# A graph network's opening in another order: load order, first edge searches and first count blocks

## What was changed

The `W_neigh` load is issued ahead of `heads` on ScalarE's queue, and all `x` loads but the first two wait until `heads` has landed. GpSimd fetches window 0 before row 4. VectorE's `low` steps are spread otherwise between the searches, and the keys are turned after message 15 instead of 17. The first one-hot block stands ahead of more of the `low` steps, and the first four units of counts (13 products) are built between messages 20 to 24; their copies by ScalarE move too.

```diff
-LOWS_ROW = (0, 1, 2, 3, 5)
-LOWS_WINDOW = (7, 9, 11, 13, 15)
-KEYS_AT = 17
+HEADS_FIRST = 2
+LOWS_ROW = (0, 0, 1, 2, 4)
+LOWS_WINDOW = (6, 7, 8, 10, 11)
+KEYS_AT = 15
+LOWS_HOT = (13, 16, 18, 20, 22, 25)
+FIRST_HOT = 1
+EARLY_UNITS = [(0,) if p == 20 else (1,) if p == 21 else (2,) if p == 22 else (3,) if p == 23 else () for p in range(25)]
+EARLY = 4
...
             for group, tiles in enumerate(XT_GROUPS):
+                if group == HEADS_FIRST:
+                    sp.wait_ge(heads_in, 16)
...
-            for t in range(5):
+            def get_row(t):
...
-            for t in range(5):
+
+            def get_window(t):
...
+            for t in range(4):
+                get_row(t)
+            get_window(0)
+            get_row(4)
+            for t in range(1, 5):
+                get_window(t)
...
                 if tile == KEYS_AT:
                     turn_keys(0)
-            for g in range(LEAD):
+                for unit in EARLY_UNITS[tile]:
+                    for g in range(BANK_STARTS[unit], BANK_STARTS[unit] + BANKS[unit]):
+                        count(g)
+            for g in range(BANK_STARTS[EARLY], LEAD):
                 count(g)
...
+            act.dma_start(wn[:, :, :], neigh_w[0]).then_inc(wn_in, 16)
             act.dma_start(heads_i, heads.rearrange("(a r) -> a r", a=1).broadcast_to([NP, ROWS])
                           ).then_inc(heads_in, 16)
-            act.dma_start(wn[:, :, :], neigh_w[0]).then_inc(wn_in, 16)
...
                 if tile == KEYS_AT:
                     keep_keys(0)
+                for unit in EARLY_UNITS[tile]:
+                    keep_counts(unit)
             act.wait_ge(bias_in, 16)
-            for g in range(LEAD):
+            for g in range(BANK_STARTS[EARLY], LEAD):
                 counted(g)
...
             make_keys(0)
             dve.wait_ge(constants, 6)
-            for tile in range(done, KEYS_AT + 1):
-                low(0, tile)
-            done = max(done, KEYS_AT + 1)
-            for w in range(5):
-                for tile in range(done, min(NT, done + 2)):
+            for upto in LOWS_HOT:
+                for tile in range(done, upto):
                     low(0, tile)
-                done = min(NT, done + 2)
-                make_hot(w)
+                done = upto
+                if upto > KEYS_AT:
+                    make_hot(LOWS_HOT.index(upto) - FIRST_HOT)
             assert done == NT, done
             make_hot_d(0)
             make_hot(5)
```

## What the kernel has to compute

```python
def _L0_gnn_ref(features, W_self, W_neigh, bias, src, dst):
    deg = jax.ops.segment_sum(ones, dst, num_segments=n)
    inv_deg = jnp.where(deg > 0, 1.0 / jnp.maximum(deg, 1.0), 0.0)[:, None]
    h = features
    for l in range(3):
        agg = jax.ops.segment_sum(h[src], dst, num_segments=n) * inv_deg
        h = h @ W_self[l] + agg @ W_neigh[l] + bias[l]
        if l < 2:
            h = jax.nn.relu(h)
    return h

x = _layernorm(x + _L0_gnn_ref(x, L0_gnn_W_self, L0_gnn_W_neigh, L0_gnn_bias, src, dst), axis=-1)
W = jnp.zeros((d, d)).at[rows, cols].set(w_est)   # rows, cols = src, dst; w_est = edge_weight
x = _layernorm(x + x @ W, axis=-1)
```

## Baseline

| what | value |
| --- | --- |
| time, median of 3 (lowest to highest) | 673.26 us (673.2 to 674.3) |
| the profiled execution, its own time | 673.51 us |
| its span on the core | 671.7 us |
| granted TensorE clock, mean | 0.988 of full speed |
| TensorE busy | 645.0 us (96%) |
| VectorE busy | 467.4 us (70%) |
| ScalarE busy | 188.2 us (28%) |
| GpSimd busy | 37.6 us (6%) |
| TensorE's first product starts | 8.78 us |
| last message starts before, first product of the sums starts | 34.2 us, 39.85 us |

### One profiled run, no edit

The page is one execution under the profiler, slowest core; times in us unless marked ns, Lnnn a source line. Parts: engine busy times, 40 slices in busy tenths (PEclk is TensorE's granted clock), DMA queues, the critical chain, the costliest instruction groups (busy, mean ns, idle before and its releaser), DMA issues.

```text
span 671.7 us, 9657 instructions
## 1 busy us (share of the span) xinstructions
PE 645.0 (96%) x3507; PEld 410.8 (61%) x3507; DVE 467.4 (70%) x1213; ACT 188.2 (28%) x468; POOL 37.6 (6%) x52
## 2 busy tenths in 40 slices
PE   4989999999999999999999999999999999999992
PEld 3856667777777776855555555558555555555551
DVE  3789998777877774577778745555366667666665
ACT  2445555555555553411011010104211111111111
POOL 5500000000000000000000000000110010010000
PEclk9979999999999999999999999999999999999997
DMA  8200000000000102621111111115311211211100
GB/s 249 73 17 12 14 16 16 16 9 17 16 17 16 31 24 66 156 72 46 31 47 40 38 39 39 40 53 147 100 43 54 57 48 54 55 52 52 35 23 25
DMA packets 33276, 32.83 MB, mean 49 GB/s; under 512 B 3899, under 2 KB 32315, under 8 KB 33226
## 3 DMA queue, kind: packets, MB, share of 16 engines
q1 hardware_dynamic: 31736, 30.55, 16.3%
q0 software_dynamic: 1088, 1.16, 0.7%
q10 hardware_dynamic: 402, 0.47, 0.3%
HBM read 22.56 MB, written 9.60 MB: 48 GB/s over the span
## 4 chain that ended last, share of the span: by engine, by line
PE 90%; DVE 6%; DMA 1%; issue 1%; ACT 0%; ACTq 0%; POOL 0%
PE agg L527 58%; PE own L539 9%; PE agg L446 6%; PE turn L479 4%; PE own L446 4%; PE mix L479 3%; PE mix L496 3%; PE turn L488 2%; DVE hot L848 2%; DVE hot L843 1%; DMA wn<-w_neigh 1%; DMA out<-hot 0%; DVE agg_sb L879 0%; DVE messages L802 0%; DVE counts L827 0%
## 5 line engine op out<-in xcount | busy, mean ns | idle before, releaser
L527 PE MATMUL agg<-messages,counts 125*128 125x512 f16 x1875 | 491.0, 382 | 0.1
L527 PEld LDWEIGHTS agg<-messages,counts 125*128 125x128 f16 x1875 | 179.8, 98 | 177.0 <-issue 1.9
L843 DVE TENSOR_TENSOR hot<-early 128x896 f16<-128x896 f16 (+1 forms) x100 | 66.7, 667 | 32.4 <-PE mix L479 32.0
L879 DVE TENSOR_REDUCE agg_sb<-agg 125x256 f32<-125x512 f32 x75 | 51.7, 689 | 52.2 <-PE agg L527 51.7
L479 PE MATMUL turn<-hot 128*128 128x125 f16 x325 | 82.2, 259 | 4.2 <-DVE hot L848 3.2
L848 DVE TENSOR_TENSOR hot<-early 128x500 f16<-128x500 f16 (+1 forms) x200 | 76.7, 426 | 0.0
L479 PE MATMUL mix<-hot 128*128 128x125 f16 x300 | 73.8, 250 | 0.0
L692 ACT ACTIVATE feat_out<-turn,bias_t 128x125 f32<-128x125 f32 x100 | 31.1, 363 | 150.3 <-PE turn L488 150.3
L674 ACT ACTIVATE counts<-turn 125x500 f16<-125x500 f32 (+1 forms) x100 | 53.1, 531 | 52.1 <-PE turn L479 52.0
L674 ACT ACTIVATE counts<-mix 125x375 f16<-125x375 f32 x100 | 51.0, 510 | 48.3 <-PE mix L479 48.3
L539 PE MATMUL own<-ws,feat_in 128*125 128x256 f32 x208 | 53.5, 379 | 0.0
(11 more groups left out here) (119 smaller groups left out, 550.4 us busy)
## 6 DMA issues: line engine op xcount, KB each, us to landing
feat_in<-feat_t SPq DMA_DIRECT2D x100, 125.0 KB, 2.1
feat_t<-feat_out SPq DMA_DIRECT2D x50, 125.0 KB, 2.1
feat_out<-x SPq DMA_DIRECT2D x25, 125.0 KB
out<-hot SPq DMA_DIRECT2D x25, 125.0 KB
counts<-xt SPq DMA_DIRECT2D x5, 375.0 KB, 8.0
ws<-w_self SPq DMA_DIRECT2D x3, 256.0 KB, 3.3
wn<-w_neigh SPq DMA_DIRECT2D x2, 256.0 KB, 2.8
counts<-xt SPq DMA_DIRECT2D x4, 125.0 KB, 7.6
```

Source lines behind the costliest of these rows:

```text
L527: ins = nc.tensor.matmul(agg_of(layer, tile)[:, :], counts[:, tile, NP * q:NP * q + 128], messages[:, q, :], start=(q == 0), stop=(q == NT ...
L843: v.tensor_tensor(hot[:, w % 2, 0:128 * n].rearrange("p (v n) -> p v n", n=n), ramp[:, :, 0:n], key_src[:, first:first + n].unsqueeze(1).b ...
L879: step(v.tensor_reduce(agg_sb[:, :], agg_of(layer, tile)[0:NP, :].rearrange("p (q f) -> p f q", q=2), AX.X, ALU.add))
```

## Measured

New time over old: 1.0047, so close to no change.

| | before | after |
| --- | --- | --- |
| time, median of 5 (lowest to highest) | 673.70 us (673.20 to 674.76) | 676.91 us (676.12 to 677.78) |
| ratio, 95% interval | | 1.0047 (1.0032 to 1.0062) |
| the profiled execution's span | 671.7 us | 676.0 us |
| keys begin | 25.00 us | 25.66 us |
| first product of the sums | 39.85 us | 43.85 us |

The change made the kernel 3.2 us slower. The last rows of the table say where to look: the sums of layer 0 begin 4.0 us late, and that is still 3.7 us at layer 1 and 4.1 us at the last sums. Nearly all was lost in the first 44 us. The profiled execution of the changed kernel was its slowest (677.78 us), so its trace shows 4.3 us of loss in the span where the medians show 3.2.

The account below looks back on a forecast made before the run. The prediction took two opening chains, TensorE waiting for weights and VectorE for heads, with VectorE full from 34.2 to 41 us, as the bound. 673.3 - 4 (earlier sums) - 1 (clock) = 668.3 us, between 665.5 and 671.0 us.

Parts of the forecast that it names:

- The weights about 3 us earlier and heads about 1.5 us earlier: Opening loads: with two x tiles ahead instead of all, weights land about 3 us and heads about 1.5 us earlier.
- Window 0 is fetched sooner, so that the keys, begun at 25.00 us, begin about 5 us earlier: VectorE's opening: no wait for message 0 between first rows, window 0 fetched sooner, keys about 5 us earlier.
- VectorE's whole work up to 39.27 us stays some 28 us and now fills nearly all of the time from its start: VectorE before the sums: some 28 us of work, now nearly without gaps, so its end moves by about 4 us.
- TensorE keeps pace: TensorE's messages: start 3 us earlier, 13 of 30 count products done between them; 4 us won at the sums' start.
- The smaller gap should also keep some of the clock: TensorE's clock, 34.2 to 41 us and until 52 us: 3.4 us lost to it, 1 us counted as gain.
- Nothing behind is tied to absolute time: After the start of the sums: the 4 us won there reach the kernel's end.
- The way to slower that was named: Messages 2 and on: late x loads starve TensorE, six low-clock messages cost 7 us, near 675 us; slower 3%.

## Review

### Why the prediction was wrong

Forecast were 668.3 us, 5 us below the kernel before; measured were 676.91 us, 3.2 us above it. The main cause of the measured 3.2 us: the fetch of the fifth edge row ("row 4"), on which VectorE's whole later work hangs, came 1.6 us later than VectorE had reached it before (24.86 against 23.27 us), while everything around it had been moved earlier, so that it was stood for. VectorE waited 3.96 us with only ten of the `low` steps done (the steps that split off the second half of a message, after which its PSUM bank is free), TensorE waited 3.27 us for a bank that the next of them frees, and its granted clock then was 0.52 from 28 to 34 us. That the wait brought the low clock fits all runs: between 14 and 34.2 us it fell only here and with the `low` steps put back, where TensorE stood 5.24 us at a stretch; in the others no wait there was longer than 1.9 us and the clock stayed at 1.00. The sums of layer 0 began at 43.85 instead of 39.85 us, and those 4.0 us reached the last sums (658.92 against 654.84 us).

Two parts of the change make the fetch late, and only together. Before, row 4 landed at 21.9 us and had 1.4 us to spare. Window 0 ahead of row 4 moves its issue from 16.66 to 18.94 us. Holding the x loads back until heads has landed leaves the DMA engines nearly idle from 5.25 to 7.5 us and drags the bulk traffic on, so that the fetch takes 5.92 us and not the 3.3 to 3.7 us that the same fetch took at 19 us where x was not held. With either taken back alone the loss was gone: all rows fetched first, 673.28 us; x not held back, 673.17 us. With both kept, and only the bulk loads behind x moved after message 18, it was gone too: 673.09 us, the fetch in 3.49 us. And the order of the fetches put alone into the kernel before cost nothing (672.84 us). The changed kernel took 676.91 us.

Point by point:

- "The weights about 3 us earlier and heads about 1.5 us earlier" was right in kind: TensorE began at 4.75 instead of 8.78 us (4.0 us), VectorE at 6.28 instead of 7.50 us (1.2 us). The 1.2 us are what holding x back bought: without it VectorE began at 7.78 us.
- "Window 0 is fetched sooner, so that the keys, begun at 25.00 us, begin about 5 us earlier" is the step that failed. Window 0 was issued only 0.9 us sooner (17.36 against 18.24 us), because GpSimd first stood 2.94 us for VectorE's place in row 0. And here the keys did not wait for window 0: VectorE's program makes them after the place in row 4 is found, so what counted was the fetch that had been put behind it. The keys began 0.7 us later. Only with all rows fetched first did window 0 become the gate, and VectorE stood 0.76 us for it. The time from issue to landing of a row fetch stood in the trace of before (5.9 us in the median) and was left out of the sum.
- "VectorE's whole work up to 39.27 us stays some 28 us and now fills nearly all of the time from its start" was misread and failed for the same reason. The trace of before has 24.4 us of VectorE's work from 7.50 to 39.27 us; the rest was waits, 6.5 us of them for ScalarE's halves of the messages. The change did cut those to 2.2 us in the first 40 us, but put 8.6 us of waits for row fetches in their place. Even with x not held back VectorE stood 5.3 us in all for row fetches, since it now comes to each earlier than it can land. There the sums began at 38.70 us, 1.15 us earlier than before, where 4 us had been forecast.
- "TensorE keeps pace" failed. It began 4.0 us earlier, but the messages have five banks, so it can be at most five messages ahead of VectorE's `low` steps, and those stand behind VectorE's waits for DMA. It stood 1.27, 0.42 and 3.27 us for them. Putting the old, larger numbers of `low` steps back won 1.0 us by the medians, which the intervals don't tell from nothing (675.87 us): row 4 still came at 24.49 us, and TensorE stood 5.24 us for the keys instead.
- "The smaller gap should also keep some of the clock" was turned round. By the working of the forecast (what the clock lacked, times the length of the stretch, idle time included, so at most this much) it cost 0.17 x 20.2 + 0.16 x 11.0 = 5.2 us from 14 to 52 us, against 0.28 x 6.8 + 0.14 x 11.0 = 3.4 us before. Even the 1 us counted as gain is not shown: with all rows fetched first the clock stayed at 1.00 up to 110 us, the sums began 0.8 us earlier than before, and the time was the same as before within 0.2%. VectorE, 9.6 of 10 us busy at 72 to 82 us, is the likely reason.
- "Nothing behind is tied to absolute time" held for the loss, which was passed on nearly whole. It did not hold for small gains: with x not held back layer 1 began 2.3 us earlier than before (263.08 against 265.35 us), one of its messages stood 0.8 us for a feature load, and the last sums began 1.2 us earlier. In the medians, 0.3 us with an interval across zero, this can't be told from nothing.
- The way to slower that was named, x loads landing too late for the messages and near 675 us, had the right chain (TensorE starved, then low clock) and the wrong link: TensorE stood only 0.37 us for x, and 5.0 us for VectorE. Its sum also took as won 5 us that were not, and priced a message in the low clock at 2.04 us, where three of them took 1.7 us each (28.58 to 33.70 us): that its time lies near the measured one is luck.

The Trainium skill, DMA: Bandwidth & Descriptors, section on queues, rings and completion order, says that each DMA engine takes turns between the queues that have work for it, a packet at a time. That would make a small fetch wait for its share beside bulk loads; the trace agrees in direction (5.92 us beside 139 to 206 GB/s, 3.49 us beside 34 to 103), but not finely: with the order of the fetches alone changed, the first 2.75 us of the fetch ran beside 66 to 177 GB/s and it landed after 3.5 us. No run here splits the fetch into its turns, nor what it waits for the fetches ahead of it in its own queue. The Trainium skill, TensorE: Matmul & The Clock Gate, part 1, says that the array runs at 1.2 GHz after idleness and at 2.4 GHz after sustained work; the 0.52 after the wait of 3.27 us agrees; the 0.72 of the kernel before, from 34.2 to 41 us, came where TensorE was still busy 4.79 of 6.80 us.

What stays open: with the whole load order put back the kernel was 1.4 us faster than before (672.06 us, ratio 0.9979, 0.9969 to 0.9989), and with only the x loads released it was not (0.9994, 0.9983 to 1.0006). Their traces differ in VectorE's waits for row fetches (3.0 and 5.3 us), but the sums began at 39.23 and 38.70 us, so where the faster one gains is not shown.

### What to carry to other kernels

When a DMA with a latency of several microseconds stands in a chain of search and fetch, follow its issue and its landing, not the order of the work on the engines: moving the engines' work earlier can only turn hidden latency into waits (here VectorE's waits for row fetches went from nothing to 8.6 us), and a fetch put one place back in its queue can become the gate. Holding bulk loads back until a small one has landed left the DMA engines idle here and moved the bulk under later latency-critical fetches; delaying the loads that nobody needed yet took the whole loss away with one line. And where an engine frees another's buffers behind a DMA wait, the other stands as well; but freeing more of them ahead of that wait helps little when the other soon needs what the DMA feeds.

### What the runs showed of the hardware

The same 62.5 KB row fetch (125 rows of 125 int32) took from 3.3 to 7.9 us from issue to use, depending on when it ran: 3.32, 3.49 and 3.61 us for row 4 once the bulk loads were over, 6.76 us beside them at 14.85 us, 7.6 us for row 0 of the changed kernel, issued at 8.25 us just as the held back x loads ran, and 7.9 us for the same row with the `low` steps put back. Issuing row 0 1.2 us earlier than before so brought it in at 15.9 us, no more than half a microsecond before the kernel before used its own (16.36 us).

In the changed kernel the clock did not fall during TensorE's wait of 3.27 us but after work had begun again: it was 1.00 from 22.70 to 25.80 us, message 15, at 25.89 us, still took 1.10 us for its four products as at full clock, and then the clock was 0.50 from 26.99 to 27.88 us. The next eight products of messages, begun at 28.58 us, took 3.62 us where eight at full clock take 1.89 us. With the `low` steps put back, where the wait was 5.24 us, it fell inside the wait: 1.00 from 22.70 to 24.70 us and 0.50 from 24.80 to 27.80 us.
